# Joining the softmax merge with the gate, and a feed-forward network with the layer norm and projection after it, in a graph-network kernel on one core

### Which function is being tuned?

```python
x = x + L0_gnn(layernorm(x))     # attention over edges, and over each node's own loop:
#   logits = leaky_relu(x_l[src] + x_r[dst]) . att          4 heads of 64
#   a = exp(logits - segment_max);  out = segment_sum(a / segment_sum(a) * x_l[src]) + bias
xn = layernorm(x)
#   shared = 256 -> 256 -> 128 -> 256 (relu);  4 experts of 256 -> 128 -> 64 -> 256 (relu)
#   gates = softmax(xn @ gW + gb); the two best experts, weighted by the softmax of their gates
x = x + shared(xn) + weighted_experts(xn)
xn = layernorm(x)
xp = relu(xn @ W_proj.T + b_proj)                           # entry of the third layer
agg = segment_max(xp[src], dst)                             # and so on
```

### What does the change do?

The node's own logits move into the carry stage. The third bias is folded into the rows of `x_l` and taken off those of `x_r` at their making, so the merge adds none. Merge and gate become one unrolled stage, in which VectorE weights group g+1 before it adds and normalizes group g; `ge` has three buffers and its first three groups are gathered in the carry stage. `ol` is read a second time. In the feed-forward stage the loop is replaced by one unrolled schedule that runs across groups; `C` works in pairs of tiles on two PSUM buffers, and the layer norm, transposes and projection of group g-1 (`X`, `Y`) stand between the products of group g.

```diff
             @block.sync   # carry stage
+                def own_rows(g):
+                    w = slice(g * TU, (g + 1) * TU)
+                    if g >= 2:
+                        sp.wait_ge(s_sl, g - 1)
+                    sp.dma_start(ol[:, g % 2], own_l[:, w, :]).then_inc(s_ol[g % 2], 16)
+                    sp.dma_start(orr[:, g % 2], own_r[:, w, :]).then_inc(s_or[g % 2], 16)
+                own_rows(0)
+                own_rows(1)
                 load(sp, X[:, 0:NT - 1, :], a["x"][0:(NT - 1) * P, :].rearrange("(t p) f -> p t f", p=P))
...
+                for g in range(2, SELF_FIRST + 2):
+                    own_rows(g)
                 sp.wait_ge(s_cr, KQ + 1)
                 store(sp, soft_carry[0:NE_T, :].rearrange("(q k) f -> q k f", k=KQ), crow[:, :, :])
+                for g in range(SELF_FIRST + 2, NG):
+                    own_rows(g)
                 sp.wait_ge(stored, total["stored"])
...
+                for g in range(NM):          # GpSimd, NM = 3
+                    end_rows(pool, g)
...
+                def self_logits(g):          # VectorE
+                    b, w = g % 2, slice(g * TU, (g + 1) * TU)
...
+                    nc.vector.tensor_tensor(orr[:, b], orr[:, b], ol[:, b, :, 0:F], ALU.add).then_inc(s_sz, 1)
...
+                    nc.vector.scalar_tensor_tensor(out=orr[:, b], in0=orr[:, b], scalar=0.0,
+                                                   in1=att8[:, :].unsqueeze(1).broadcast_to([P, TU, F]),
+                                                   op0=ALU.max, op1=ALU.mult).then_inc(s_sq, 1)
...
+                    step(nc.vector.tensor_reduce(self_l[:, w, :], orr[:, b].rearrange("p t (h c) -> p t h c", h=H), AX.X, ALU.add))
...
+                for g in range(SELF_FIRST):  # before the run rows are awaited, SELF_FIRST = 1
+                    self_logits(g)
...
+                for g in range(SELF_FIRST, NG):  # after the run rows are weighted
+                    self_logits(g)
...
             def _(pool):  # merge and gate stage
+                run_rows(0)
+                run_rows(1)
+                pool_more(pool)
+                for g in range(NG):
+                    if g + 2 < NG:
+                        pool.wait_ge(s_msum, g + 1)
+                        alone(pool)
+                        run_rows(g + 2)
+                    if g + NM < NG:
+                        end_rows(pool, g + NM)
...
+                total_(0)                    # TensorE
+                pe.wait_ge(loaded, total["gate0"])
+                for g in range(1, NG):
+                    total_(g)
+                    gates(g - 1)
+                gates(NG - 1)
...
+                exp(0)                       # ScalarE
+                for g in range(NG):
+                    if g + 1 < NG:
+                        exp(g + 1)
+                    if g:
+                        copies(g - 1)
+                    deviation(g)
+                copies(NG - 1)
...
+                exponents(0)                 # VectorE
+                weights(0)
+                for g in range(NG):
+                    if g + 1 < NG:
+                        exponents(g + 1)
+                        weights(g + 1)
+                    added(g)
+                    variance(g)
+                    if g:
+                        take(g - 1)
+                    normalize(g)
...
+            XP_SLOTS = {2: (0, 1, 2), 3: (3, 4), 4: (5, 6)}   # feed-forward stage
+            def schedule():
...
+                for m in range(NM_):
+                    fill = []
+                    if m + 2 < NM_:
+                        fill += [("A", m + 2, u) for u in a_units[(m + 2) % NN]]
+                    if m + 1 < NM_:
+                        fill += [("B", m + 1, hf) for hf in HALVES]
+                    g, n = divmod(m, NN)
+                    tiles = [(g - 1) * TU + j for j in XP_SLOTS.get(n, ())] if g else []
+                    fill += [("X", t, None) for t in tiles]
+                    for i in range(max(NPR, len(fill))):
+                        if i < len(fill):
+                            yield fill[i]
+                        if i < NPR:
+                            yield "C", m, i
+                    if tiles:
+                        yield "Y", tiles[-1], None
+                for j in range(TU):
+                    yield "X", (NG - 1) * TU + j, None
+                yield "Y", NT - 1, None
...
-            ORDER = ["A0", "A1", "B0", "A2", "B1", "C0", "A3", "B2", "C1", "A4", "B3", "C2", "B4", "C3", "C4"]
-                with pe.Fori(0, NG) as g:
-                    for u in ORDER:
...
-        norm_phase("xp", F, XT, xp_phase)
```

More of the change, by code:

```diff
@@ L656, in low @@
                     v(nc.vector.tensor_tensor(xr_lo[:, t, :], rowb[:, t % 4, 1, 0:F], xr_hi[:, t, :].bitcast(F32), ALU.subtract))
+                dve.wait_ge(loaded, total["loaded"])
+                for s, op in enumerate((ALU.add, ALU.subtract)):
+                    v(nc.vector.tensor_tensor(bias_lr[:, s, :], bias_lr[:, s, :], gat_bias[:, :], op))
                 stats(0)
@@ L1003, in graph_block_kernel @@
         X = sb("X", [P, NT, F])
-        s_tail, s_cg, s_lr, s_cpn, s_cm, s_ct, s_ce, s_cx, s_cb, s_cw, s_cs, s_cr = (sem(n) for n in (
+        XT = sb("XT", [P, KF, NP])
+        gate = sb("gate", [P, NT, 8])
+        s_bt = sem("ffn0_bias_step")
+        held = ExitStack()
+        NETS = [(2, P)] + [(1, 64)] * 4
+        ones_row = [0] + [1] * 4
+        w1 = [sb(f"f0w1_{n}", [P, KF, ch * P], c=held) for n, (ch, _) in enumerate(NETS)]
+        w2 = [sb(f"f0w2_{n}", [P, ch, h2], c=held) for n, (ch, h2) in enumerate(NETS)]
@@ new lines, in graph_block_kernel, with ffn0_weights, pool_, sp_ @@
+        w3 = [sb(f"f0w3_{n}", [h2 + ones_row[n], F], c=held) for n, (_, h2) in enumerate(NETS)]
+        sb3 = sb("f0sb3", [P, F], c=held)
+        NB1 = 2 + 4 + 1 + 4
+        brow = sb("f0brow", [NB1, P], c=held)
+        def ffn0_weights(c):
+            def pool_(pool):
+                nc.gpsimd.memset(brow[:, :], 0.0).then_inc(s_bt, 1)
+            def sp_(sp):
+                load(sp, w1[0][:, :, :], a["L0_ffn_sW1"].rearrange("(k p) n -> p k n", p=P))
+                load(sp, w2[0][:, :, :], a["L0_ffn_sW2"].rearrange("(k p) n -> p k n", p=P))
+                load(sp, w3[0][:, :], a["L0_ffn_sW3"])
+                load(sp, sb3[:, :], row(a["L0_ffn_sb3"], F))
+                for n in range(4):
+                    load(sp, w1[n + 1][:, :, :], a["L0_ffn_eW1"][n].rearrange("(k p) n -> p k n", p=P))
+                    load(sp, w2[n + 1][:, 0, :], a["L0_ffn_eW2"][n])
+                    load(sp, w3[n + 1][0:64, :], a["L0_ffn_eW3"][n])
+                    load(sp, w3[n + 1][64:65, :], a["L0_ffn_eb3"][n:n + 1])
+                sp.wait_ge(s_bt, 1)
+                load(sp, brow[0:2, :], a["L0_ffn_sb1"].rearrange("(a n) -> a n", a=2))
+                load(sp, brow[2:6, :], a["L0_ffn_eb1"])
+                load(sp, brow[6:7, :], a["L0_ffn_sb2"].rearrange("(a n) -> a n", a=1))
+                load(sp, brow[7:11, 0:64], a["L0_ffn_eb2"])
+            return pool_, sp_
@@ new lines, in graph_block_kernel @@
+        own_l = xl_tab.rearrange("(t p) f -> p t f", p=P)
+        own_r = xr_tab.rearrange("(t p) f -> p t f", p=P)
+        NM = 3
+        s_ol, s_or = ([sem_(f"own_{n}_rows_landed{b}") for b in range(2)] for n in ("left", "right"))
+        s_ge, s_gc = [sem_(f"end_rows_landed{b}") for b in range(NM)], [sem_(f"run_rows_of_nodes_landed{b}") for b in range(2)]
+        s_sz, s_sq, s_sl = sem_("self_z_ready"), sem_("self_relu_att_ready"), sem_("self_logits_ready")
+        mc = ExitStack()
+        ge, gc = sb("ge", [P, NM, TU, SW], c=mc), sb("gc", [P, 2, TU, SW], c=mc)
@@ L1005, in graph_block_kernel @@
+        s_tail, s_cg, s_lr, s_cpn, s_cm, s_ct, s_ce, s_cx, s_cb, s_cw, s_cs, s_cr = (sem_(n) for n in (
             "x_tail_cleared", "run_rows_landed", "run_dst_broadcast", "run_masks_ready", "run_maxima_turned", "run_top_step",
@@ L1136, in _, with own_rows @@
             def _(sp):
[L1137 to L1142, removed]
+                def own_rows(g):
+                    if g >= 2:
+                        sp.wait_ge(s_msum, g - 1)
+                    sp.dma_start(ol[:, g % 2], own_l[:, g * TU:(g + 1) * TU, :]).then_inc(s_ol[g % 2], 16)
@@ L1144, in _ @@
+                own_rows(0)
+                own_rows(1)
+                load(sp, wg[:, :, :], a["L0_ffn_gW"].rearrange("(k p) n -> p k n", p=P))
+                load(sp, gb[:, :], row(a["L0_ffn_gb"], 4))
+                total["gate0"] = total["loaded"]
+                for g in range(2, NG):
+                    own_rows(g)
+                sp_more(sp)
             @block.gpsimd
             def _(pool):
[L1146 to L1152, removed]
-                    for j in range(TU):
-                        for buf, ix, tab in ((ge, ie, soft_tab), (gc, ic, soft_carry)):
-                            pool.indirect_dma_start(buf[:, b, j, :], None, tab,
```

(281 more changed lines are left out.)

308 lines of the change are left out of this document (102 added, 206 removed).

### What does the profiler show before the change?

The page is one execution under the profiler, slowest core; times in us unless marked ns, Lnnn a source line. Parts: engine busy times, 40 slices in busy tenths (PEclk is TensorE's granted clock), DMA queues, the critical chain, the costliest instruction groups (busy, mean ns, idle before and its releaser), DMA issues. The chain is left out here.

```text
span 4588.3 us, 68770 instructions
## 1 busy us (share of the span) xinstructions
PE 3017.3 (66%) x14965; PEld 2166.8 (47%) x14966; DVE 2837.4 (62%) x5013; ACT 1412.0 (31%) x3833; POOL 2331.9 (51%) x2672
## 2 busy tenths in 40 slices
PE   4789999999974579985000000000749889999988
PEld 2345555555542265553000000000737579999966
DVE  5889999999974742326444444443143338888843
ACT  1523333333320032222000000000343148888841
POOL 1377777777745500000777777775700643333354
PEclk8989999999986768988555555555866999999999
DMA  4767777777764400002666666665412248887753
GB/s 127 257 192 232 233 233 234 233 233 234 233 207 129 116 6 0 0 0 68 206 203 206 213 206 206 212 206 169 124 43 113 75 153 237 236 237 237 237 158 105
DMA packets 542423, 774.29 MB, mean 169 GB/s; under 512 B 66644, under 2 KB 439661, under 8 KB 542363
## 3 DMA queue, kind: packets, MB, share of 16 engines
q1 hardware_dynamic: 437003, 472.20, 31.8%
q0 software_dynamic: 105360, 301.40, 22.2%
HBM read 486.33 MB, written 287.05 MB: 169 GB/s over the span
## 5 line engine op out<-in xcount | busy, mean ns | idle before, releaser
L830 POOL DMA_INDIRECT xl<-xl_tab,gather_index x832 | 822.8, 989 | 263.2 <-issue 204.9
L1566 POOL DMA_INDIRECT mb<-xp_tab,max_gather_index x784 | 749.8, 956 | 240.5 <-issue 220.5
L1609 PE MATMUL ft<-ident,last_max 128*128 128x128 f32 x2 | 0.7, 431 | 1006.4 <-PEq L1535 1006.4
L800 PE MATMUL segment_sum<-xl,same 128*128 128x260 f32 x1664 | 469.0, 405 | 28.3 <-ACT state L868 10.8
L1609 PEld LDWEIGHTS ft<-ident,last_max 128*128 128x128 f32 x2 | 0.3, 206 | 1006.8 <-issue 1006.8
L768 PE MATMUL zp<-xl,ident 128*128 128x512 f32 x832 | 439.6, 610 | 18.4 <-DVE q L917 10.2
L2224 PE MATMUL eh<-xt,ew_split 128*128 128x256 f32 x2736 | 397.5, 281 | 8.0 <-DVE xt L2300 8.0
L2338 POOL CAST ew_split<-ew_raw 128x256 fp32r<-128x256 f32 x458 | 211.1, 461 | 373.4 <-DVE ew_split L2296 226.4
L2209 PE MATMUL ey<-ew_split,eh_split 128*128 128x256 f32 x2736 | 394.5, 280 | 0.2 <-DVE eh_split L2314 0.2
L771 PE MATMUL zp<-xr_hi,onehot 128*128 x832 | 385.0, 484 | 0.0
L1588 DVE SCALAR_TENSOR_TENSOR mb<-mb,keep 128x256 f32<-128x256 f32 x672 | 326.6, 486 | 90.2
(11 more groups left out here) (435 smaller groups left out, 6454.9 us busy)
## 6 DMA issues: line engine op xcount, KB each, us to landing
soft_tab<-state SPq DMA_DIRECT2D x208, 528.0 KB
max_tab<-mb SPq DMA_DIRECT2D x112, 896.0 KB
ew_raw<-in_L_ffn_W1p SPq DMA_DIRECT2D x228, 256.0 KB, 4.9
ew_raw<-in_L_ffn_W2p SPq DMA_DIRECT2D x114, 256.0 KB, 5.0
ew_raw<-in_L_ffn_W2p SPq DMA_DIRECT2D x57, 512.0 KB, 6.3
dlb<-dl_tab SPq DMA_DIRECT2D x104, 256.0 KB, 3.4
slot_x<-slot_zeros SPq DMA_DIRECT2D x19, 768.0 KB, 19.8
xs<-slot_x SPq DMA_DIRECT2D x57, 256.0 KB, 3.8
```

What stands on the lines that cost most here:

```text
L800: nc.tensor.matmul(ob[t % 2][:, 0:XW], same[:, t, :], xl[:, k, t, :], start=True, stop=True).then_inc(s_o, 1)
L830: pool.indirect_dma_start(xl[:, k, t, :], None, xl_tab, bass.IndirectOffsetOnAxis(ix[:, k, t:t + 1], 0)).then_inc(s_row[k][t // HS], 16)
L1566: pool.indirect_dma_start(mb[:, b, t, :], None, xp_tab, bass.IndirectOffsetOnAxis(ix[:, b, t:t + 1], 0)).then_inc(s_mrow[b], 16)
```

### How fast was the old version?

| what | value |
|---|---|
| median of three runs | 4588.51 us |
| the profiled execution, its span | 4589.98 us, 4588.3 us |
| TensorE, VectorE, ScalarE, GpSimd busy | 66%, 62%, 31%, 51% |
| mean granted TensorE clock | 0.811 |
| carry stage, by the timeline | about 1350 to 1410 us |
| merge stage | about 1410 to 1600 us |
| gate stage | about 1600 to 1685 us |
| routing and feed-forward loop | about 1685 to 2065 us |
| projection stage | about 2065 to 2165 us |

### Faster or slower?

Faster: a run takes 3.0% less time than it did.

The kernel after takes 4452.29 us (median of four runs, 4450.74 to 4455.93) against 4588.62 us before: a ratio of 0.9701 (95% interval 0.9684 to 0.9717), 136 us less. The forecast was 4508 us and 80 us less. The profiled execution has a span of 4449.1 us, at a mean granted clock of 0.825 (0.811 before). In the views PE is TensorE, PEld its weight loads, DVE VectorE, ACT ScalarE, POOL GpSimd and SPq the queue of SyncE.

What follows compares the result with a forecast made beforehand. Stages were taken not to overlap, each with its own bound. Savings of 60 to 65 us (merge and gate, net of carry) and 15 to 20 us (feed-forward and projection) made 80 us: 4508 us, range 4455 to 4558.

Steps and rivals of the forecast that it cites:

- the first half of the sum: Carry, merge and gate: joining merge and gate saves 60 to 65 us, net of the longer carry stage.
- The term for feed-forward and projection: Feed-forward and projection stages: output-buffer wait and projection start mostly go, less the projection's TensorE cost; 15 to 20 us saved.
- Carry 30 us longer, because the own logits of four groups are loaded behind the store of the carried rows, with two buffers: Carry stage: loading and VectorE alternate for groups 3 to 6, so it ends some 30 us later.
- Merge and gate in one stage, about 180 us in place of 275: Joined stage: VectorE, about 23 us a group, sets the pace; gate products hide, gathers stay just below.
- The waits for the output buffer go: Feed-forward loop: TensorE's waits for the output buffer, 31.8 us in all, mostly go.
- TensorE "91% busy at a clock of 0.91": Feed-forward loop: TensorE's busy share and granted clock as read before the change; no saving stated for the clock.
- The projection's start is saved, against its tiles' cost between the networks: Projection: most of its start goes, but it costs TensorE about 9 us a group, in back-to-back tiles awaiting ScalarE's copies.
- The rival that was feared: Carry costs 45 us, feed-forward groups stretch 15 us each: about 4610 us, called unlikely; chance of slower 0.06.

### Why the prediction fell short

The kernel became 136 us faster where 80 was forecast. The direction was right, and so was the first half of the sum, 60 to 65 us against 71 in the traces. The term for feed-forward and projection was too small, 15 to 20 us against 66, mainly because it gave the clock nothing.

- **Carry 30 us longer, because the own logits of four groups are loaded behind the store of the carried rows, with two buffers.** Right: the stage went from 60.9 to 92.3 us, and VectorE formed the last logits 38 us after the store went out.
- **Merge and gate in one stage, about 180 us in place of 275.** Nearly right, 268 to 166 us, but the bound was named wrongly. VectorE was put at 23 us a group; its own work takes 16.7 us, and it waits about 3.1 for rows that GpSimd gathers. A steady group takes 19.9 us. GpSimd's 14 gathers, put "just below" VectorE, are just above it. The gate's products do hide: TensorE is busy for 17.8 of 20 us beside the others. With the weighting one group ahead undone, the kernel took 4483.44 us against 4452.29, 31 us more, since VectorE then waited 7.6 us a group for TensorE's sum.
- **The waits for the output buffer go.** Right, 31.8 us fell to 1.8.
- **TensorE "91% busy at a clock of 0.91".** This is the step that failed. The clock was read as a level of the stretch and got no term in the sum. It is a mean of 1.00 and of about 10 us near 0.50 at each group's edge, and it is the waits themselves that bring the fall. Removing them thus paid twice. With the kernel before otherwise unchanged and TensorE only kept busy during these waits, by products that nobody reads, the clock stayed at 1.00 and the kernel took 4558.96 us against 4591.75, 33 us less, though the waits were not shortened. A group went from 53.85 to 49.17 us on the mean. That is some 33 of the 49 us by which this term was too small.
- **The projection's start is saved, against its tiles' cost between the networks.** The sum of 15 to 20 us out of waits of 31.8 us means that the forecast put this part at a net loss of some 12 to 17 us, without writing out the terms. It is about nothing: with the networks unrolled but layer norm and projection left as their own stage of 99 us, the kernel took 4453.9 us, against 4452.29 with them interleaved (ratios of 0.9699 and 0.9701 to the kernel before). Interleaved, the tiles add 12.85 us to each of six groups, and 24 us of tail remain, 101 us in all. This is most of the rest that the term missed.

Of the 136 us, some 71 come from carry, merge and gate (the first half of the change), and some 66 from feed-forward and projection (the second half). The main cause of the second half's gain is the networks' own schedule: outputs in pairs of tiles on two buffers, with products of other networks between them, across groups. Which of these three counts most was not tried. A group without the projection goes from 53.85 to 44.27 us, 9.6 us on the mean of six: 4.7 us is the clock, by the run with the filled waits, and 4.5 us the waits, by the trace. Times seven, that is 67 us against the 66 measured.

The first half alone took 4513.61 us against 4591.75 and left the second half's stages at their old 485.2 us. Merge and gate together became 102 us shorter, of which the longer carry stage takes back 31. Two things are behind the 102 us: merge and gate stood one behind the other and now run at once on different engines, and VectorE's work in them fell from 173 to 111 us, since the own logits moved to the carry stage and the bias addition went. Of these only the weighting one group ahead, 31 us, was tried by itself; how the rest divides is not shown.

The rival that was feared was a carry stage 45 us longer and each feed-forward group stretched by 15 us, by back-to-back tiles and VectorE's norm between outputs. The carry stage became 31 us longer. The tiles do stretch a group, by 12.85 us, of which about 3 us are waits for ScalarE's copies (22 us in all). But the forecast already counted about 9 us of that as TensorE's work for the projection, and the stage of 99 us is gone in return.

### What carries over to other kernels?

Read the granted clock in windows as short as the waits around it, not as a stage's mean: a clock of 0.91 was two waits of 1.45 and 3.1 us followed by some 10 us near half speed, and removing the waits paid about double their length (9.6 us a group for 4.5). Ask of each overlap whether the two sides have different bounds: merge and gate had, and joined they lost 102 us, some of it by work that left the stage; in the networks TensorE is busy for 50 of 50 us, the projection needs the same engine for 16 of 20 us, and putting one between the other gained nothing. When an engine's work is hidden behind another's, look for the next one close behind: in the joined stage VectorE, put at the limit, waits 3 us a group for GpSimd's gathers.

### What did the runs show of the hardware that was not expected?

- Two stretches that are about equally busy were granted different clocks. The loop before, with TensorE busy for 45.56 of 50 us and its idle time in two waits of 1.45 and 3.10 us close together, was granted 0.91; the kernel after, busy for 47.02 of 50 us with waits of at most 0.6 us for ScalarE's copies, was granted 1.00.
- Extra TensorE work can make a kernel faster: ten products of 256 columns in each of seven groups gave 33 us back.
- In the joined stage most gathers of 128 rows take 0.95 us on GpSimd with 0.30 us before the next; some take up to 2.0 us, and those stand where VectorE runs its 2.02 us weightings. Whether VectorE causes that was not tried.
